# First batch reordered with the weight folding spread over it, two decay levels issued by head pair, and one feed-forward half moved to the tail

**Profile.** One profiled execution on the slowest core, in us unless ns is written; L12 is line 12 of the kernel. 1 busy time (PEld: TensorE's weight loads), 2 busy tenths in 40 slices (PEclk: granted clock), 3 DMA queues, 4 the chain that ended last, 5 costly groups with the idle time before them and its releaser, 6 DMA issues.

```text
span 1769.7 us, 40449 instructions
## 1 busy us (share of the span) xinstructions
PE 1666.1 (94%) x17108; PEld 1199.6 (68%) x17108; DVE 942.9 (53%) x1980; ACT 722.3 (41%) x1510; POOL 671.4 (38%) x852
## 2 busy tenths in 40 slices
PE   6579999999999999999999999999999999999988
PEld 3367458874688557884588746885578845887467
DVE  4764656356563657446563565636565465634521
ACT  3623463334632454234623346324542346332331
POOL 5643335243442426333352434424263242523110
PEclk9779999999999999999999999999999999999889
DMA  5110000000000000000000000000000000000000
GB/s 181 50 49 13 1 13 3 1 25 13 3 2 2 23 13 3 1 24 1 14 3 1 25 13 2 3 0 25 13 3 1 24 1 1 3 1 13 1 1 12
DMA packets 20387, 25.77 MB, mean 15 GB/s; under 512 B 1488, under 2 KB 18800, under 8 KB 20208
## 3 DMA queue, kind: packets, MB, share of 16 engines
q1 hardware_dynamic: 19872, 22.13, 3.9%
q0 software_dynamic: 336, 1.05, 0.2%
HBM read 18.98 MB, written 4.19 MB: 13 GB/s over the span
## 4 chain that ended last, share of the span: by engine, by line
PE 80%; DVE 8%; issue 3%; ACT 3%; POOL 1%; DVEq 0%; POOLq 0%; ACTq 0%
PE ring L1533 19%; PE ring L1548 18%; PE ring L1519 6%; PE ring L1694 5%; PE ring L1479 5%; PE attn_out L1714 5%; PE ring L1652 3%; PE ring L1587 3%; PE ring L1674 3%; PE ring L1677 2%; PE ring L1471 2%; PE ring L1697 2%; DVE maxes L1284 1%; PE ring L1557 1%; DVE big L1217 1%
## 5 line engine op out<-in xcount | busy, mean ns | idle before, releaser
L1284 DVE TENSOR_REDUCE maxes<-ring 128x2 f32<-128x1024 f32 (+6 forms) x293 | 197.8, 732 | 90.9 <-PE ring L1677 90.0
L717 POOL TENSOR_TENSOR rstd<-mean_var,eps_and_power 128x2 f32<-128x2 f32 x96 | 19.4, 202 | 480.4 <-DVE mean_var L1126 480.4
L1548 PE MATMUL ring<-w_down,big 128*128 128x256 f32 x768 | 172.3, 379 | 0.0
L769 POOL TENSOR_TENSOR big<-big,decay_blocks 128x256 f32<-128x256 f32 x192 | 140.9, 763 | 52.5 <-issue 48.9
L1548 PEld LDWEIGHTS ring<-w_down,big 128*128 128x128 f32 x768 | 144.3, 190 | 18.8
L740 POOL TENSOR_TENSOR mix<-mix,z_t 128x512 f32<-128x512 f32 x80 | 85.3, 1096 | 117.6 <-DVE mix L1173 117.6
L1694 PE MATMUL ring<-big 32*128 32x512 f32 (+3 forms) x1024 | 127.0, 480 | 0.9 <-issue 0.8
L1533 PE MATMUL ring<-maxes,w_mlp 128*128 128x256 f32 x512 | 125.2, 401 | 2.6 <-ACT maxes L921 2.2
L1217 DVE TENSOR_TENSOR big<-big,decay_blocks 128x256 f32<-128x256 f32 x192 | 122.2, 662 | 1.0
L982 ACT ACTIVATE big<-ring,up_bias 128x256 f32<-128x256 f32 x192 | 80.6, 471 | 94.2 <-PE ring L1533 94.2
L1533 PE MATMUL ring<-maxes,w_up 128*128 128x256 f32 x512 | 116.3, 381 | 0.7 <-ACT maxes L917 0.7
(11 more groups left out here) (192 smaller groups left out, 3304.1 us busy)
## 6 DMA issues: line engine op xcount, KB each, us to landing
x_in<-in_x SPq DMA_DIRECT2D x8, 512.0 KB, 3.8
out<-x_z_xb SPq DMA_DIRECT2D x8, 512.0 KB, 2.9
delta<-in_x SPq DMA_DIRECT2D x7, 512.0 KB, 4.0
w_mlp<-in_wm SPq DMA_DIRECT2D x2, 1024.0 KB, 6.3
w_mlp<-in_w_exp_t SPq DMA_DIRECT2D x1, 1028.0 KB, 9.4
v_ones<-in_w_con SPq DMA_DIRECT2D x1, 1024.0 KB, 11.6
w_mlp<-in_low_up SPq DMA_DIRECT2D x1, 1016.0 KB, 6.3
w_attention<-in_low_down SPq DMA_DIRECT2D x1, 1016.0 KB, 8.6
```

What stands on the lines that cost most here:

```text
L769: nc.gpsimd.tensor_tensor(kv, kv, dv.unsqueeze(2).to_broadcast([P, T // (2 * s), s]), ALU.mult).then_inc(*one(kg_level))
L1284: nc.vector.tensor_reduce(maxes[:, t % 2, qt, 32 * gs[0] + row:32 * gs[-1] + row + 1:32], banks[:, first:last, lo:hi], AX_X, ALU.max).then ...
L1548: ins = mm(ps[:, a * D:(a + 1) * D], gelu(tag, m)[:, tok:tok + P], wd[:, m, :], start=(m == 0), stop=(m == NF - 1))
```

**Old kernel.**

| | value |
|---|---|
| time, median of 3 runs | 1766.43 us (1762.59 to 1770.13) |
| the profiled execution | 1771.52 us, span 1769.7 us |
| TensorE busy (matmul) | 1666.1 us, 94% |
| VectorE / ScalarE / GpSimd busy | 942.9 / 722.3 / 671.4 us |
| granted TensorE clock, mean | 0.968 |
| chain that ended last | PE 80%, DVE 8%, issue 3%, ACT 3% |

**Computes.**

```python
def butterfly(y, weights, dim):            # 10 stages, stride s = 1, 2, 4 ... 512
    for stage in range(weights.shape[0]):
        s = 2 ** stage
        nb = dim // (2 * s)
        yr = y.reshape(*lead, nb, 2, s)
        a, b = yr[..., 0, :], yr[..., 1, :]
        w = weights[stage].reshape(nb, s, 2, 2)
        na = w[..., 0, 0] * a + w[..., 0, 1] * b
        nb2 = w[..., 1, 0] * a + w[..., 1, 1] * b
        y = jnp.stack([na, nb2], axis=-2).reshape(*lead, dim)
    return y

def ffn(x):                                # blocks F and G, 256 -> 1024 -> 256
    h = gelu(butterfly(x @ W_exp + b_exp, up_weights) + up_bias)
    return butterfly(h, down_weights) @ W_con + b_con + down_bias

def step(h, xs):                           # block A, one token of the recurrence, 4 heads of 128 x 64
    qi, ki, vi, wi = xs
    kv = ki[..., :, None] * vi[..., None, :]
    oi = einsum('bhk,bhkv->bhv', qi, h + u * kv)
    return h * exp(wi)[..., None] + kv, oi

x = x + A(layernorm(x)); x = x + ffn(layernorm(x))
x = x + attention(layernorm(x)); x = x + mlp(layernorm(x)); x = x + ffn(layernorm(x))
```

**Patch.** The list is reordered in three places.

1. Batch 0. The first two "hd" stages are put early, from mix0 to the second k; "w_con" is loaded earlier, and the stages get buffers, temporaries and semaphores of their own. "hu" follows, over w, k and r. The projections v, ga and g, which came ahead of the levels or of r, now stand between levels; the last "hd" stage stands between levels 6, 7 and kt. The value-bias rows are made inside the levels, and "tw" and "fin" are split up over the mixer's tail. Two more elements of batch 0: the second half of the token difference goes from GpSimd to VectorE, and the first layer norm takes both halves' statistics first.
2. Every batch. Levels 0 and 1 are issued pair by pair (level 0 and level 1 of heads 0 and 1, then of heads 2 and 3), mixed with r and with the transposes of the MLP's input, and "tree" stands one r earlier.
3. The last batch. G of batch 6 (the down projection, "dn") moves: its first token half goes to the places around block B's norm of batch 7, where the second half stood, and the second half goes to the tail, three quarters behind the last attention division and one behind the MLP's norm. The last batch gets its own residual tile, and some of the gelu outputs another place.

No matmul is added or dropped. Left out below are the hunks that only pass the batch number on, rename a semaphore, or choose the other residual tile.

```diff
@@ -78,8 +78,10 @@
         return [("A", lv, i) for i in range(PAIRS if lv < SMALL else H)]
 
     o = [("divide", 3)] + [("w", h) for h in range(H)] + [("g",), ("wo", 0), ("wo", 1), ("norm", "M", 0), ("r", 0),
-                                                         ("r", 1), ("norm", "M", 1), ("r", 2), ("r", 3), ("tree",)]
-    o += level(0) + level(1) + [("zt", "M", 0), ("zt", "M", 1)] + up("M", 0, 0, 1)
+                                                         ("r", 1), ("norm", "M", 1), ("r", 2), ("tree",), ("A", 0, 0),
+                                                         ("r", 3), ("A", 1, 0), ("zt", "M", 0), ("A", 0, 1),
+                                                         ("zt", "M", 1), ("A", 1, 1)]
+    o += up("M", 0, 0, 1)
     o += level(2) + up("M", 0, 2, 3) + level(3) + [("xbm", 0)] + up("M", 1, 0, 1) + level(4) + [("xbm", 1)]
     o += up("M", 1, 2, 3)
     o += level(5) + dn("M", 0, 0, 1) + [("place",)] + level(6) + dn("M", 0, 2, 3) + [("norm", "G", 0)]
@@ -187,10 +189,9 @@
     return [(0, "low", kind, i) for i in range(LOW - 1)]
 
 
-def woven(main, extra):
-
-    share = [{"k": 1.0, "v": 1.0, "ga": 1.0, "w": 1.0, "g": 1.0, "r": 1.0, "A": 0.3, "kt": 0.3}.get(s[1], 0.0)
-             for s in main]
+def woven(main, extra, weights):
+
+    share = [weights.get(s[1:3], weights.get(s[1], 0.0)) for s in main]
     o, done, at = [], 0.0, 0
     for part, step in zip(share, main):
         done += part
@@ -207,21 +208,31 @@
 
 def folded_into(main):
 
-    def moved(o, anchor, steps):
-        return behind([s for s in o if s not in steps], anchor, steps)
-
-    low_rank = [[(0, kind, n, c) for n in (3, 0, 4) for kind in kinds]
-                for c in range(NC) for kinds in (("x5",), ("blend", "mix"))]
-    main = moved(main, (0, "k", 0, 1), low_rank[0] + low_rank[1])
-    main = moved(main, (0, "k", 1, 1), low_rank[2] + low_rank[3])
-
-    start, end = main.index((0, "wa")) + 1, main.index((0, "s", 0))
-    ups = high_steps("hu") + [(0, "upb")]
-    o = main[:start] + [(0, "fin", 2), (0, "fin", 3)] + woven(main[start:end], ups + high_steps("hd")) + main[end:]
-    for step, new in (((0, "mix0"), low_steps("up")), ((0, "ga", 1), low_steps("down")),
-                      ((0, "s", 2), [(0, "biases")]), ((0, "norm", "N", 1), [(0, "tw", 0), (0, "tw", 1)]),
-                      ((0, "ogt", NC - 1), [(0, "tw", 2), (0, "tw", 3)]),
-                      ((0, "clear_maxes"), [(0, "fin", 0), (0, "fin", 1)])):
+    def steps(*names):
+        return [(0, *name) for name in names]
+
+    def low_rank(c):
+        return [(0, kind, n, c) for kinds in (("x5",), ("blend", "mix")) for n in (0, 3, 4) for kind in kinds]
+
+    def level(lv):
+        return steps(*(("A", lv, i) for i in range(PAIRS if lv < SMALL else H)))
+
+    start, end = main.index((0, "wa")), main.index((0, "s", 0))
+    part = steps(("wa",), ("k", 0, 0), ("k", 0, 1)) + low_rank(0) + steps(("k", 1, 0), ("k", 1, 1)) + low_rank(1)
+    ups, downs = high_steps("hu") + [(0, "upb")], high_steps("hd")
+    part += steps(*(("w", h) for h in range(H)), ("k", 2, 0)) + low_steps("down") + steps(("k", 2, 1), ("k", 3, 0), ("k", 3, 1))
+    part += steps(("r", 0), ("r", 1), ("tree",), ("r", 2), ("r", 3))
+    part = woven(part, downs[NF:2 * NF] + ups, {"k": 1.0, "w": 1.0, "r": 1.0})
+    levels = steps(*(("A", lv, i) for i in range(PAIRS) for lv in (0, 1))) + steps(("v", 0, 0), ("v", 0, 1)) + level(2) + steps(("v", 1, 0), ("v", 1, 1))
+    levels += level(3) + steps(("ga", 0), ("ga", 1)) + level(4) + steps(("rows",), ("g",)) + level(5) + steps(("place",))
+    levels += level(6) + level(7) + steps(("kt", 0), ("kt", 1), ("biases",), ("kt", 2), ("kt", 3))
+    rest, join = main[end:], main.index((0, "ao", 0)) - end
+    late = woven(levels + rest[0:join], downs[2 * NF:], {("A", 6): 1.0, ("A", 7): 1.0, "kt": 1.0})
+    o = main[:start] + downs[NF // 2:NF] + steps(("fin", 2), ("fin", 3)) + part + late + rest[join:]
+    for step, new in (((0, "mix0"), low_steps("up") + downs[0:NF // 2]),
+                      ((0, "norm", "N", 1), [(0, "tw", 0), (0, "tw", 1), (0, "tw", 2)]),
+                      ((0, "ogt", NC - 1), [(0, "tw", 3), (0, "fin", 0)]),
+                      ((0, "clear_maxes"), [(0, "fin", 1)])):
         o = behind(o, step, new)
     return o
 
@@ -237,16 +248,33 @@
     return behind(o, (0, "zt", "B", 1), early[2:])
 
 
+def last_mixer(main):
+
+    o = [s for s in main if s[0:3] != (B - 2, "dn", "G")]
+    first = dn("G", 0, 0, 1, 2, 3)
+    for at, new in ((("zt", "B", 0), first[0:1]), (("proj", 0, 1, 0), first[1:3]), (("zt", "B", 1), first[3:])):
+        o = behind(o, (B - 1, *at), [(B - 2, *step) for step in new])
+    return o
+
+
+def kept_back(end):
+
+    second = [(B - 2, *step) for step in dn("G", 1, 0, 1, 2, 3)]
+    return behind(behind(end, (B - 1, "divide", NG - 1), second[0:3]), (B - 1, "norm", "M", 1), second[3:])
+
+
 def whole_program():
 
     ahead = [step for step in merged_steps(None, None, 0) + attention_steps(-1, 0) if step[0] == 0]
     first = merged_steps(0, None, 1 if B > 1 else None)
     until = first.index((0, "zt", "F", 0))
     o = folded_into(ahead + first[0:until]) + first_half(first[until:], attention_steps(0, 1 if B > 1 else None))
-    for b in range(1, B):
-        new = b + 1 if b + 1 < B else None
-        o += merged_steps(b, b - 1, new) + attention_steps(b, new)
-    return o + merged_steps(None, B - 1, None)
+    for b in range(1, B - 1):
+        o += merged_steps(b, b - 1, b + 1) + attention_steps(b, b + 1)
+    end = merged_steps(None, B - 1, None)
+    if B == 1:
+        return o + end
+    return o + last_mixer(merged_steps(B - 1, B - 2, None)) + attention_steps(B - 1, None) + kept_back(end)
 
 
 ROUNDS = "abc"
...
@@ -393,11 +421,19 @@
         zty = maxes[:, :, :, :].rearrange("p a t k -> p a (t k)")
         values = vaug[:, 0:NT * NH * 24].rearrange("p (m s e) -> p m s e", s=3, e=HD)
 
-        def gelu(tag, m):
-
+        xb_last = delta[:, :, :].rearrange("p c t -> p (c t)").rearrange("p (t d) -> p t d", t=NT)
+
+        def xb(b):
+            return xb_last if 0 < b == B - 1 else xb_all
+
+        def gelu(b, tag, m, hf):
+
+            cs = slice(hf * HT, (hf + 1) * HT)
             if tag == "F":
-                return big[:, m, :]
-            return big[:, 12 + m, :] if m < 4 else vaug[:, (m - 4) * T:(m - 3) * T]
+                return big[:, m, cs]
+            if tag == "G" and hf == 1 and b == B - 2:
+                return big[:, 8 + m // 2, m % 2 * HT:(m % 2 + 1) * HT]
+            return big[:, 12 + m, cs] if m < 4 else vaug[:, (m - 4) * T + hf * HT:(m - 4) * T + (hf + 1) * HT]
 
         qp, kp = big[:, 0:4], big[:, 4:8]
         pt = {"a": dec[:, :, :], "b": big[:, 12:16], "c": z[:, :, :]}
@@ -425,6 +461,8 @@
 
 
         def copied_number(lv, i):
+            if lv < 2:
+                return 2 * i + lv + 1
             return PAIRS * lv + i + 1 if lv < SMALL else PAIRS * SMALL + (lv - SMALL) * H + i + 1
 
         A_TOTAL = copied_number(len(LEVELS) - 1, H - 1)
...
@@ -616,7 +654,9 @@
             n = NF << i + 2
             return partial[:, n - 4 * NF:2 * n - 4 * NF]
 
-        high_stages = {"hd": [(w_con, w_mid), (w_mid, w_con), (w_con, w_mid)],
+        w_aside = big[:, 4:8, :].rearrange("p a t -> p (a t)").rearrange("p (t n) -> p t n", t=NF)
+        tmp_aside = big[:, 0:2, :].rearrange("p a t -> p (a t)").rearrange("p (r n) -> p r n", n=D)
+        high_stages = {"hd": [(w_con, w_aside), (w_aside, w_con), (w_con, w_mid)],
                        "hu": [(w_mid, w_raw), (w_raw, w_mid), (w_mid, w_raw)]}
         N_HIGH = (STAGES - LOW) * NF
         N_CONSTS = 6
@@ -625,8 +665,8 @@
 
             src, dst = high_stages[kind][i]
             if kind == "hd":
-                return src, dst, D, 1, 2, STAGES - LOW - 1 - i, N_HIGH
-            return src, dst, UW, 0, 1, i, 0
+                return src, dst, D, 1, 2, STAGES - LOW - 1 - i, tmp_aside if i < 2 else tmp_h
+            return src, dst, UW, 0, 1, i, tmp_h
 
         def col(name, i=0):
             return cols[:, COLS[name] + i:COLS[name] + i + 1]
@@ -649,11 +689,11 @@
             (wwa[:, :, :], chunked(dflt["wwa"]), proj_w_in), (wk[:, :, :], chunked(dflt["wk"]), proj_w_in),
             (w_raw, dflt["w_exp_t"].rearrange("(t p) n -> p t n", p=P), up_in),
             (twiddles[:, :, :, :, :], dflt["bw"], twiddles_in),
+            (w_con, dflt["w_con"].rearrange("(t p) n -> p t n", p=P), down_in),
             (wv[:, :, :], chunked(dflt["wv"]), proj_w_in), (wga[:, :, :], chunked(dflt["wga"]), proj_w_in),
             (wwb[:, :], dflt["wwb"], mixer_w_in), (wgb[:, :], dflt["wgb"], mixer_w_in),
             (factors["down"], dflt["low_down"], low_down_in),
             (wr[:, :, :], chunked(dflt["wr"]), mixer_w_in), (wo[:, :, :], chunked(dflt["wo"]), mixer_w_in),
-            (w_con, dflt["w_con"].rearrange("(t p) n -> p t n", p=P), down_in),
             (masks[:, :].bitcast(U16), dflt["masks"], masks_in),
```

(85 more changed lines are left out.)

15 lines of the change are left out of this document (7 added, 8 removed).

**Outcome.** New time over old: 0.9829, so faster.

| | before | after |
|---|---|---|
| median | 1768.28 us (4 runs, 1762.59 to 1774.53) | 1736.72 us (4 runs, 1733.96 to 1738.87) |
| ratio, 95% interval | | 0.9829 (0.9801 to 0.9856) |
| profiled execution's span | 1769.7 us | 1734.1 us |
| TensorE busy | 1666.1 us | 1652.0 us |
| granted TensorE clock, mean | 0.968 | 0.982 |

A forecast was written before the change was run, and what follows sets the result against it. TensorE was taken to bound the kernel through the middle, so time could come only from its waits: 13 + 2 + 3 = 18 us, so about 1749 us, 8 times in 10 between 1738 and 1760.

The forecast's parts named there:

- The levels of batches 1 to 7: Where the levels begin, TensorE idles 2.2 us; issuing by pair gets part of it, 2 us over seven batches.
- Batch 0: In batch 0's levels, two thirds of the down folding's VectorE multiply-adds move early: 12 us, plus 1 us for value-bias matmuls.
- The wait for the value-bias rows: In batch 0, value-bias matmuls no longer wait for their rows: 1 us more.
- Part was given back: In batch 0, not all is gained: the early part fills up and copies for v, ga and g stand between levels.
- The tail: In the last batch, a down half of 3.7 us fills TensorE's waits of 4.0 and 3.5 us: 3 us gained.
- The way it could have been slower: In batch 0, early scalings ahead of ScalarE's tanh wait for contraction weights: 1776 us; chance of slower 0.04.

**Why the prediction was right in direction and place, and which terms were wrong.**

The forecast was 1749 us, 18 us faster, as 13 us from batch 0, 2 us from the levels of the other batches and 3 us from the tail. Measured were 1736.7 us, 30 us faster and 1.3 us under the lower end of the range. The direction and the places were right; one term was too small by a factor of ten and had the wrong cause.

**The levels of batches 1 to 7: forecast 2 us, measured alone 20.3 us (16.1 to 24.6).** Larger matmuls put between the bursts of small ones, which keep TensorE from running out of instructions, are the main cause of the measured 30 us. The step of the prediction that failed was that TensorE stands 2.2 us idle where the levels begin and that issuing them by pair gets only a part of that. The gap was seen with its right size, 1.9 to 2.4 us in six of seven batches, 13 us in all, but taken for a wait that the new order would hardly shorten. It is no wait for another engine. TensorE runs 224 of the 256 small matmuls of levels 0 and 1, each with its weight load, in 2.3 us, and comes to the end of the instructions that have been fetched: the gap stands at the same matmul in kernels with different waits, in the middle of a head's group, and ends 1.3 to 1.6 us after a 16 KB instruction transfer. Counted from the start of the run, TensorE's instruction behind each gap has a number that leaves 193 or 194 when divided by 256, the number of instructions to a transfer. A block of 256 lasts some 1.3 us in such a burst (an estimate from the 224), and the next one is ready 3.3 to 3.8 us after TensorE has entered it. Making GpSimd's decay products (the tree) wait for the MLP's norm, which they hold up and which the transposes behind the levels need, freed the norm (0.73 instead of 3.09 us) but left the gap standing and gained nothing (0.9994); the pairwise order alone gained 3.9 us; the old order of levels with larger matmuls put between the bursts gained 16.4 us. The steps with larger matmuls give the fetch its time.

On this the Trainium skill, page "Runtime: NRT & Kernel Launch", section "Instruction fetch mechanics", says that instructions come in blocks of 16 KiB, 256 of them, that the sequencer fetches the next block while it executes the current one, and that the cost is mostly hidden. The trace agrees on the 16 KB and the 256; hidden it is not here, at 1.9 to 2.4 us a batch.

The rest of this term is TensorE's clock. Between the last matmuls of block A's output in batch 0 and in batch 7, 17.0 us were lost to stretches granted half the clock in the profile of before, and 8.5 us in that of after. That it costs was seen with 4 useless matmuls added among these levels in each batch: 13 us of work more, 4.2 us of idle time less, the stretch no longer, the loss down to 5.1 us. But that run was not faster than before (3.5 us slower): what the clock gave back went on the added work. What makes the clock fall is not settled: with the pairwise order alone the loss was down to 10.2 us, though the gap still stood.

**Batch 0: forecast 13 us, measured alone 11.3 us (7.4 to 15.2).** The size holds, the cause only in part, so the closeness is partly luck. The forecast put the gain in VectorE's multiply-adds leaving the levels and counted v, ga and g between the levels as a cost. With the folding early but these projections ahead of projection r, 2.5 us were gained (-0.9 to 5.8): in the profile the levels and what follows them are 7.9 us shorter, but they begin 2.0 us later, since g waits 10.5 us for a tanh behind the folding's scalings (4.7 us before). So the early folding pays together with moving the projections. Between the levels these lengthened that stretch by 3.9 us, but it began 9.4 us earlier: g no longer waits, and the bursts of small matmuls are broken up, which took the gaps of missing instructions in batch 0's levels from 6.2 us before to 2.6 us after. The wait for the value-bias rows, counted as 1 us, was 2.0 us and is gone. Part was given back, as was said: the 24 multiply-adds take 15.8 us instead of 14.2 us.

**The tail: forecast 3 us, measured alone 5.0 us (2.1 to 7.8).** The mechanism held. The moved half was counted as 16 matmuls of 0.23 us, 3.7 us; each float32 matmul is recorded twice, so it is 32 and 7.3 us, and it filled the wait of 4.0 us and part of the next. Filling the first wait with useless matmuls gained nothing that the times show (ratio 1.0001, 0.9981 to 1.0021), so it is mainly the moved work that pays.

**The way it could have been slower**, early scalings holding up the tanh, did not come about in batch 0 as changed: the first low-rank matmuls behind that tanh began at 20.8 us instead of 20.1 us. It did show when g stood ahead of r.

The three parts alone add up to 36.6 us, the whole to 30.2 us; whether 6 us are lost between them or are noise is not settled. Nor is the gain split exactly between idle time and clock, since the half clock falls differently in each execution: before ran from 1755.6 to 1776.6 us.

**What to carry to other kernels.**

An idle stretch put down to "issue", with no engine behind it, inside a run of identical small instructions, deserves a look at the instruction queue: if a fetch ends just before the stretch does, and the number of the instruction behind it always leaves the same remainder on division by the instructions of one fetch (256 here), interleave the small matmuls with large ones that are to be done anyway. A gap that repeats in every batch is worth its size times the batches, so settle what it waits for before discounting it. In the tail, useful work moved into a wait paid about what the wait held; useless work in the same place showed no gain, though it kept the clock up.

**What was not expected of the hardware.**

- TensorE can outrun its instructions. 224 matmuls of 32 columns and 225 weight loads ran in 2.3 us; the next came 2.4 us later, 1.4 us after a 16 KB transfer had ended. With bursts of 64 between larger ones, the kernel after has at most 0.2 us of it in any of batches 1 to 7.
- Taking one wait away brought the other back: with the norm freed from the tree (0.74 instead of 3.09 us), the whole change lost 0.6 us of waiting between the transposes in a batch and found 0.6 to 1.3 us of missing instructions in each of batches 3 to 6.
- Two VectorE operations of 0.70 us together took 3.09 us beside GpSimd's tree. The Trainium skill, page "SBUF — State Buffer", section "Who interferes with whom", says that the two engines share a port pair, and that when VectorE runs in a two-port mode, whichever issues first holds it for the whole instruction while the other is blocked. The trace agrees: each of the two ended 0.15 us after an operation of the tree had ended, and with the tree moved behind them they took 0.73 us. Which mode they ran in it does not show.
